# The output sums of an attention block moved from VectorE to ScalarE and GpSimd, with a later second hop of the row maxima and a new order

### What is the reference?

```python
x = x + _L0_attn_ref(xn, ...) + _L0_ffn_ref(xn, ...)
xn = _layernorm(x, axis=-1)
x = x + _L1_attn_ref(xn, ...) + _L1_ffn_ref(xn, ...)

def _L1_attn_ref(x, q_w, q_b, kv_w, kv_b, o_w, o_b):
    q = (x @ q_w + q_b)...                       # 16 heads of 16
    att = jnp.einsum('bhqd,bhkd->bhqk', q, k) * (1.0 / np.sqrt(HD))
    att = att + build_alibi_bias(NH, Tx)[None]
    att = jnp.where(causal[None, None], att, -jnp.inf)
    att = jax.nn.softmax(att, axis=-1)
    y = jnp.einsum('bhqk,bhkd->bhqd', att, v)
    return y.transpose(0, 2, 1, 3).reshape(Bx, Tx, Cx) @ o_w + o_b
```

### What does the change do?

The order in which TensorE takes the entries of its cycle is another, with the lateness of all entries higher; "out" stands 10 periods behind where it stood 7 or 8. The planner counts 8000 ns instead of 4000 between the end of a lift and the spread, and 4500 instead of 4000 from the spread to the first logits. An "out" product is copied from PSUM to `o` by ScalarE, then added to `res` by GpSimd, and `res` is stored; before, VectorE added it to the residual into `o`, and `o` was stored.

```diff
@@ CYCLE (begin, and the places of rows and out; all 73 entries are in another order)
-    ("weigh", 1, 6), ("exp", 19, 6), ("exp", 20, 6), ("max", 8, 4), ("exp", 21, 6), ("out", 0, 7), ("out", 2, 8),
-    ("out", 3, 8), ("exp", 22, 6), ("max", 17, 4), ("exp", 23, 6), ("exp", 24, 6), ("max", 6, 4), ("exp", 25, 6),
...
-    ("weigh", 6, 6), ("max", 12, 3), ("max", 13, 3), ("exp", 36, 6), ("exp", 37, 6), ("exp", 0, 5),
...
-    ("exp", 14, 5), ("exp", 15, 5), ("weigh", 0, 5), ("rows", 0, 4), ("exp", 16, 5), ("exp", 17, 5),
...
+    ("exp", 32, 9), ("exp", 33, 9), ("weigh", 6, 9), ("max", 15, 7), ("exp", 34, 9), ("exp", 35, 9),
+    ("exp", 36, 9), ("max", 18, 7), ("weigh", 7, 9), ("exp", 37, 9), ("max", 11, 6), ("max", 12, 6),
+    ("exp", 0, 8), ("exp", 1, 8), ("exp", 2, 8), ("weigh", 8, 9), ("max", 16, 6), ("exp", 3, 8), ("exp", 4, 8),
...
+    ("out", 1, 10), ("exp", 15, 8), ("max", 0, 6), ("exp", 16, 8), ("exp", 17, 8), ("out", 2, 10), ("out", 3, 10),
+    ("rows", 0, 7), ("exp", 18, 8), ("weigh", 0, 8), ("max", 10, 6), ("max", 7, 6), ("exp", 19, 8),
...
@@ plan()
-        pl.give("ACT", end + 4000, t - 0.5, ("spread", t, 0), 330)
+        pl.give("ACT", end + 8000, t - 0.5, ("spread", t, 0), 330)
...
-                ready = max(ready, pl.when("spread", t, 0) + 4000)
+                ready = max(ready, pl.when("spread", t, 0) + 4500)
...
-            pl.give("DVE", now + 165, rank, ("sum", t, x), 616, last if x == OUTS - 1 else None, "slot")
+            def copied(end, t=t, x=x):
+                pl.give("POOL", end, NG * t + 4.5, ("total", t, x), 1300, last if x == OUTS - 1 else None)
+
+            pl.give("ACT", now + 165, rank, ("sum", t, x), 530, copied)
@@ sync: the store
-                    sp.wait_ge(s_au, used[slot["out", t, OUTS - 1]])
-                    sp.dma_start(outd[t], o[:, :, :]).then_inc(s_out, 16)
+                    sp.wait_ge(s_total, OUTS * (t + 1))
+                    sp.dma_start(outd[t], res[:, :, :]).then_inc(s_out, 16)
@@ scalar
+            def copy_out(b, x, n):
+                act.wait_ge(s_a, n + 1)
+                act.wait_ge(s_shift, shifts[b, 2 * x + 1])
+                nc.scalar.copy(o[:, 2 * x:2 * x + 2, :].rearrange("p t n -> p (t n)"),
+                               abank[n % A_SLOTS][:, 0:512]).then_inc(s_ocopy, 1)
@@ vector
-            def summed(b, x, n):
-                dve.wait_ge(s_a, n + 1)
-                dve.wait_ge(s_shift, shifts[b, 2 * x + 1])
-                V.tensor_tensor(o[:, 2 * x:2 * x + 2, :].rearrange("p t n -> p (t n)"), abank[n % A_SLOTS][:, 0:512],
-                                res[:, 2 * x:2 * x + 2, :].rearrange("p t n -> p (t n)"), ALU.add).then_inc(s_au, 1)
@@ gpsimd
+            def total(b, x):
+                mine = slice(2 * x, 2 * x + 2)
+                pool.wait_ge(s_ocopy, OUTS * b + x + 1)
+                pool.tensor_tensor(res[:, mine, :], res[:, mine, :], o[:, mine, :], ALU.add).then_inc(s_total, 1)
```

More of the change, by code:

```diff
@@ L1210 @@
 CYCLE = (
-    ("weigh", 1, 6), ("exp", 19, 6), ("exp", 20, 6), ("max", 8, 4), ("exp", 21, 6), ("out", 0, 7), ("out", 2, 8),
-    ("out", 3, 8), ("exp", 22, 6), ("max", 17, 4), ("exp", 23, 6), ("exp", 24, 6), ("max", 6, 4), ("exp", 25, 6),
-    ("weigh", 2, 6), ("weigh", 3, 6), ("exp", 26, 6), ("exp", 27, 6), ("max", 18, 4), ("max", 0, 4),
-    ("exp", 28, 6), ("exp", 29, 6), ("exp", 30, 6), ("weigh", 4, 6), ("exp", 31, 6), ("exp", 32, 6),
-    ("exp", 33, 6), ("max", 15, 4), ("max", 14, 4), ("exp", 34, 6), ("exp", 35, 6), ("weigh", 5, 6),
@@ L1221 @@
-    ("exp", 14, 5), ("exp", 15, 5), ("weigh", 0, 5), ("rows", 0, 4), ("exp", 16, 5), ("exp", 17, 5),
-    ("exp", 18, 5), ("max", 3, 3), ("max", 5, 3),
+    ("exp", 32, 9), ("exp", 33, 9), ("weigh", 6, 9), ("max", 15, 7), ("exp", 34, 9), ("exp", 35, 9),
+    ("exp", 36, 9), ("max", 18, 7), ("weigh", 7, 9), ("exp", 37, 9), ("max", 11, 6), ("max", 12, 6),
+    ("exp", 0, 8), ("exp", 1, 8), ("exp", 2, 8), ("weigh", 8, 9), ("max", 16, 6), ("exp", 3, 8), ("exp", 4, 8),
+    ("exp", 5, 8), ("max", 5, 6), ("weigh", 9, 9), ("max", 9, 6), ("exp", 6, 8), ("exp", 7, 8), ("exp", 8, 8),
@@ new lines @@
+    ("out", 0, 10), ("max", 1, 6), ("exp", 9, 8), ("exp", 10, 8), ("max", 13, 6), ("weigh", 10, 9),
+    ("exp", 11, 8), ("exp", 12, 8), ("exp", 13, 8), ("weigh", 11, 9), ("max", 6, 6), ("exp", 14, 8),
+    ("out", 1, 10), ("exp", 15, 8), ("max", 0, 6), ("exp", 16, 8), ("exp", 17, 8), ("out", 2, 10), ("out", 3, 10),
+    ("rows", 0, 7), ("exp", 18, 8), ("weigh", 0, 8), ("max", 10, 6), ("max", 7, 6), ("exp", 19, 8),
+    ("exp", 20, 8), ("exp", 21, 8), ("weigh", 1, 8), ("exp", 22, 8), ("exp", 23, 8), ("max", 14, 6),
@@ L1223 @@
+    ("max", 3, 6), ("exp", 24, 8), ("exp", 25, 8), ("weigh", 2, 8), ("weigh", 3, 8), ("exp", 26, 8),
+    ("exp", 27, 8), ("exp", 28, 8), ("max", 17, 6), ("max", 2, 6), ("exp", 29, 8), ("exp", 30, 8),
+    ("weigh", 4, 8), ("weigh", 5, 8), ("max", 8, 6), ("max", 4, 6), ("exp", 31, 8),
 )
@@ L1465, in attend @@
         s_out = sem("t_out_stored")
+        s_ocopy, s_total = sem("t_out_copied"), sem("t_out_total")
         ORDER = plan()
@@ L1471, in attend @@
         first_max = [min(slot["max", t, u] for u in range(NU)) for t in range(GROUPS)]
-        used = [sum(e[0] != "rows" for e in in_slot[:n + 1]) for n in range(len(in_slot))]
+        used = [sum(e[0] == "max" for e in in_slot[:n + 1]) for n in range(len(in_slot))]
         in_ring = [e for e in ORDER["PE"] if e[0] == "exp"]
@@ L1536, in _ @@
                     if t > 0:
-                        sp.wait_ge(s_au, used[slot["out", t - 1, OUTS - 1]])
                         sp.wait_ge(s_out, 16 * t)
@@ L1554, in free_slot @@
                     pe.wait_ge(s_al, before[1] + 1)
+                elif before[0] == "out":
+                    pe.wait_ge(s_ocopy, OUTS * before[1] + before[2] + 1)
                 else:
@@ L1688, in _ @@
                     spread(t)
+                elif what == "sum":
+                    copy_out(t, x, slot["out", t, x])
                 elif what == "yhigh":
@@ L1769, in _ @@
                                         ALU.subtract).then_inc(s_ow, 1)
-                elif what == "sum":
-                    summed(t, x, slot["out", t, x])
         @block.gpsimd
@@ L1832, in _ @@
                     low(t, x)
+                elif what == "total":
+                    total(t, x)
                 elif what == "shift":
```

### Where does the old version spend its time?

The page is one execution under the profiler, slowest core; times in us unless marked ns, Lnnn a source line. Parts: engine busy times, 40 slices in busy tenths (PEclk is TensorE's granted clock), DMA queues, the critical chain, the costliest instruction groups (busy, mean ns, idle before and its releaser), DMA issues.

```text
span 2691.1 us, 56476 instructions
## 1 busy us (share of the span) xinstructions
PE 2511.4 (93%) x21670; PEld 1421.7 (53%) x21670; DVE 2209.8 (82%) x3022; ACT 1842.1 (68%) x3375; POOL 1124.2 (42%) x1436
## 2 busy tenths in 40 slices
PE   6779989999999699999999999999999999999998
PEld 4569979999998233343443434434334344343443
DVE  3468868888887889988889889888888889998882
ACT  2247867788886167777677777677677767777676
POOL 3335545555554034434334344343443434434334
PEclk9889989999999599999999999999999999999999
DMA  2014575555554766776667857667576675776662
GB/s 74 1 44 160 182 196 167 167 181 174 183 184 154 132 126 99 156 143 106 140 107 147 156 97 147 115 130 149 95 146 121 131 146 100 156 143 111 137 84 67
DMA packets 355166, 353.44 MB, mean 131 GB/s; under 512 B 112024, under 2 KB 280366, under 8 KB 354496
## 3 DMA queue, kind: packets, MB, share of 16 engines
q1 hardware_dynamic: 345794, 346.33, 58.3%
q10 hardware_dynamic: 9104, 3.51, 0.9%
HBM read 228.62 MB, written 120.06 MB: 130 GB/s over the span
## 4 chain that ended last, share of the span: by engine, by line
PE 51%; DMA 11%; ACT 3%; DVE 2%; issue 1%; ACTq 0%; POOLq 0%; POOL 0%; DVEq 0%
PE t_y L1628 19%; PE t_r L1612 19%; DMA scr_m<-t_mrows 11%; PE t_a L1570 10%; PE t_a L1595 2%; ACT t_prob L1655 2%; DVE t_mxc L1716 2%; ACT t_mrows L1664 0%; PE t_a L1582 0%; ACTq L1672 0%; POOLq L1409 0%; ACT t_yh L1680 0%; DVE t_ysw L1729 0%; DVE t_o L1746 0%; POOL t_yn L1814 0%
## 5 line engine op out<-in xcount | busy, mean ns | idle before, releaser
L1655 ACT ACTIVATE t_prob<-t_r 128x512 f32<-128x512 f32 (+1 forms) x2432 | 1216.1, 581 | 497.3 <-PE t_r L1612 405.9
L1716 DVE TENSOR_REDUCE t_mxc<-t_a 128x2 f32<-128x1024 f32 (+3 forms) x1216 | 1358.9, 1159 | 147.9 <-PE t_a L1570 132.9
L1612 PE MATMUL t_r<-t_q,t_k 109*128 109x128 bf16 (+4 forms) x4608 | 736.8, 280 | 68.9 <-ACT t_prob L1655 61.1
L1628 PE MATMUL t_y<-t_prob,t_v 128*32 128x512 f32 (+3 forms) x6144 | 623.9, 501 | 0.0
L1612 PEld LDWEIGHTS t_r<-t_q,t_k 102*128 102x128 bf16 (+1 forms) x4608 | 316.8, 99 | 471.7 <-ACT t_prob L1655 323.4
L1793 POOL TENSOR_SCALAR_AFFINE_SELECT t_prob<-t_prob 128x512 f32<-128x512 f32 x512 | 318.9, 635 | 409.9 <-ACT t_prob L1655 406.2
L1570 PE MATMUL t_a<-t_km,t_qm 63*128 63x128 bf16 (+4 forms) x4608 | 424.8, 281 | 28.4 <-DVE t_mxc L1716 19.5
L1570 PEld LDWEIGHTS t_a<-t_km,t_qm 51*128 51x128 bf16 (+1 forms) x4608 | 153.2, 96 | 412.7 <-DVE t_mxc L1716 255.5
L1814 POOL TENSOR_TENSOR t_yn<-t_ysw,t_rec 128x256 f32<-128x256 f32 x128 | 79.4, 620 | 503.1 <-DVE t_rec L1733 502.8
L1628 PEld LDWEIGHTS t_y<-t_prob,t_v 128*32 128x32 f32 x6144 | 141.7, 109 | 166.1 <-issue 111.7
L1168 POOL TENSOR_TENSOR j_part<-p_rest,j_part 128x1024 bf16<-128x1024 f32 x64 | 138.2, 2159 | 143.4 <-ACT j_part L985 143.4
(11 more groups left out here) (203 smaller groups left out, 3637.1 us busy)
## 6 DMA issues: line engine op xcount, KB each, us to landing
t_q<-scr_q SPq DMA_DIRECT2D x384, 128.0 KB
t_k<-scr_k SPq DMA_DIRECT2D x384, 128.0 KB
scr_q<-j_part SPq DMA_DIRECT2D x96, 256.0 KB, 3.4
scr_k<-j_part SPq DMA_DIRECT2D x96, 256.0 KB, 2.6
t_qm<-scr_q SPq DMA_DIRECT2D x384, 64.0 KB
t_km<-scr_k SPq DMA_DIRECT2D x384, 64.0 KB
scr_v<-j_v SPq DMA_DIRECT2D x32, 544.0 KB, 5.0
t_v<-scr_v SPq DMA_DIRECT2D x64, 272.0 KB
```

What stands on the lines that cost most here:

```text
L1612: mm = pe.matmul(ring[n % RING_BANKS][:, s * w + lo:s * w + hi], k_op[z][0:deep, h0 + s, j * P:(j + 1) * P], q_op[z][0:deep, h0 + s, q0 + ...
L1628: mm = pe.matmul(ybank[32 * h:32 * h + 32, q0 - 512 * c:q0 - 512 * c + w], v[t % BUFS][:, j, h * VW:h * VW + 32], prob[:, (NQ * t + r) % S ...
L1655: nc.scalar.activation(prob[:, q % SLOTS, h0:h0 + m, 0:w], ring[n % RING_BANKS][:, 0:m * w].rearrange("p (h n) -> p h n", h=m), ACT.Exp).t ...
L1716: V.tensor_reduce(out, data, AX.X, ALU.max, negate=True).then_inc(s_au, 1)
```

### How long did it take before?

| | value |
|---|---|
| time, median of 3 | 2677.41 us (2675.48 to 2687.61) |
| profiled execution | 2693.73 us, span 2691.1 us |
| busy over the span | TensorE 93%, VectorE 82%, ScalarE 68%, GpSimd 42% |
| window 1600 to 1900 us, busy | TensorE 289.66, VectorE 264.11, ScalarE 212.95, GpSimd 118.61 us |
| window 2200 to 2500 us, busy | TensorE 290.13, VectorE 268.89, ScalarE 218.25, GpSimd 123.13 us |
| granted TensorE clock, both windows | 0.98 and 0.99 |

### What happened to the run time?

Change in run time: -3.1%.

The kernel after takes 2598.49 us (median of 4 runs, 2590.95 to 2599.66), the kernel before 2679.25 us (median of 4): a ratio of 0.9687, 95% interval 0.9661 to 0.9714, so 3.1% or 80.8 us faster.

What follows compares the result with a forecast made beforehand. TensorE was taken to bound the attention loop, busy about 290 of 300 us. 2677 - 50 (stops) + 10 (ring waits) + 1 (end) = 2638, with some VectorE slot waits gone about 2635 us; range 2612 to 2672.

Steps and rivals of the forecast that it cites:

- one stall: ScalarE at the spread: its 87.0 us waiting for the rows' write and TensorE's 58.8 us waiting for exponentials are the same.
- 50 us off for the stops: TensorE's waits for exponentials: a spread 8 us behind the lift removes 50 of the 58.8 us.
- the charge of 10 us for the sums on ScalarE: ScalarE's 64 output copies, 40 us of work over 16 periods, add 10 us of new ring waits.
- VectorE's relief: Output sums of 692 ns each leave VectorE, which isn't the bound at 265 of 300 us.
- The last block's end: End of the kernel: grows by 0.6 + 1.3 - 0.7 = 1.2 us, counted as 1 in the sum.
- TensorE's waits for VectorE at the slots: Slots: some VectorE waits go as well, taking the forecast from 2638 to about 2635 us.
- the new order by itself: TensorE's cycle: matmul work and changes of its kind stay about the same, so the order should give nothing.
- The way to the other side: First logits: TensorE waits for the later spread's landing, 2 us a group, 64 groups, about 2695 us; slower by over 0.5%: 0.08.

### Why was the prediction wrong in size and right in direction?

**The main cause.** The kernel became 80.8 us faster (2598.49 us, where 2635 had been forecast) because ScalarE no longer blocks long enough on the write of the maxima's rows to stop TensorE: the planner puts the second hop, the spread, 8 us behind the lift instead of 4, and the write lands after 5.9 us at the median. In the trace after, the spread goes out 6.8 us behind the write at the median, and where the write takes longer ScalarE waits only briefly (0.56 us for a landing of 8.4 us). With the planner's hop numbers alone changed in the kernel before, it took 2601.78 us, 79.8 us less than the 2681.53 of before measured beside it; with them alone put back in the kernel after, it took 2707.43 us. The prediction had this mechanism: ScalarE's wait for the write and TensorE's wait for the exponentials are one stall, and most of TensorE's 58.8 us goes. ScalarE's 87.0 us of waits for the write and TensorE's waits for the exponentials are both gone from the lists after, and TensorE's whole idle time fell by 59.9 us, from 179.7 to 119.8.

**The step that failed: the sum counted only the idle time of the stops.** The prediction took 50 us off for the stops. In the profiled pair, which lies 93.7 us apart, it should have been about 60 of idle time and 34 more of busy time. The same 21670 matmuls took 2511.4 us of busy time before and 2477.6 after, since after twelve of the stops between 1000 and 2550 us the granted clock fell from 1.00 to 0.50, and the matmuls that followed ran at 1.2 GHz for several us: after a stop of 2.15 us that ended at 1548.57 us the windows show 0.50 from 1548 to 1554 us, with TensorE busy without a break from 1550 on. The clock over the span rose from 0.966 to 0.975, which is 26.6 of the 33.8 us; the other 7 are not accounted for (the ends of matmuls are modelled in the profile). The split of the gain is known for the profiled pair only, whose distance is 12.9 us more than that of the medians. The sign was in the table of the kernel before, a granted clock of 0.98 and 0.99 in windows where TensorE worked almost without a break. One or two hundredths of a window look small, but at (1 - clock) x length they are 3 to 6 us in each 300, beside some 10 us idle in the same 300.

**The second step that failed: the charge of 10 us for the sums on ScalarE.** The prediction let 64 copies, 40 us of ScalarE work, cost 10 us of new waits for the ring, the three banks between TensorE and ScalarE. With the sums put back on VectorE the kernel took 2597.15 us against 2598.49: no cost and no gain that can be measured. ScalarE, at 231.70 of 300 us in the window from 1600 us of the kernel after, had room for copies of some 0.59 us, and that window shows no TensorE idle at all. That VectorE's relief would give nothing, as the prediction said, holds by the same run. It holds only without the block: with the new order and the old hop numbers, the kernel took 2718.04 us with the sums on VectorE and 2707.43 with them moved.

**Two small terms.** The last block's end was to grow by 1.2 us. From TensorE's last start, for the rest of the last output products, to the end of the span it is 8.7 us before and also with the sums put back on VectorE, and 11.2 us after, so it grew by 2.5. And about 3 us of TensorE's waits for VectorE at the slots were to go: over the whole span these are 19.5 us in 38 waits before and 19.5 in 37 after, so nothing went.

**The order.** That the new order by itself should give nothing did not hold. With the old hop numbers it made the kernel 36.5 us slower, 2718.04 us against 2681.53, and why is open. With the later hop it makes it 4.6 us faster (2597.15 against 2601.78, sums on VectorE in both). It must be judged together with the hop.

**The way to the other side** was that a later spread leaves TensorE waiting at its group's first logits (2695 us), since only some 40 of the cycle's places lie between (41 of 74 by the list, which has 74 places and not 73). It didn't occur: in the planned order of the kernel with the later hop alone the spread stood only 6 to 11 exponentials ahead of the group's first one (13 to 16 before), and TensorE's waits for exponentials were 1.2 us in 1600 with no wait for a DMA.

### What carries over to other kernels?

Where an engine both computes and waits in order for a transfer that it issues, plan the distance between the issue and that wait from the landings seen in the trace and not from a guess. Here 4 us against a median of 5.9 blocked ScalarE for 87.0 us; a planned 8 us, 6.8 in the trace, left blocks so short that TensorE hardly stopped (2.4 us of waits for exponentials in the whole span), although the slowest write took 9.3. Distances between the two were not run. Moving the wait cost nothing here as the consumer had room behind it. Price a recurrent stop of TensorE as the idle time plus (1 - granted clock) of the stretch around it, read from the windows: here the second was about half of the first (26.6 beside 59.9 us). Don't price it from the chain on the page: there the write has 11% of the span before, some 296 us, and the end of the block gave 3.1%. Judge an order together with the delays that it will run with: the one that gained 4.6 us with the later hop was 1.3% slower with the earlier one.

### What did the runs show of the hardware that was not expected?

In the loop of the kernel before, where TensorE is over 96% busy, twelve stops of 1.4 to 3.2 us between 1000 and 2550 us were each followed by a stretch at half clock, 51 us in all: the granted clock is 0.98 to 0.99 in the two windows of the kernel before, 0.98 in both with the hop put back, and 1.00 in both in all three kernels without the block. The length of the stop doesn't decide it alone. A stop of 1.58 us that ended at 2429.43 us in the same kernel, and one of 2.67 us that ended at 1636.52 us with the hop put back, left the clock at 1.00; what tells them apart stays open. The stop of 2.15 us that ended at 1548.57 us came with about 7 us at half clock, some 6 of them with TensorE busy, of which half is lost, so the clock took more from the kernel there than the stop did.

A write of 24 KB landed after 4.1 to 9.3 us in the loop of the kernel after, and its median hardly moved between kernels (5.6 to 6.0 us in all six traces), whatever the order of the work around it. The last group's write landed after 1.4 us in every one of them; in the kernel after the DMA share at that time is 0.05, against 0.74 in the loop. That points to the traffic beside it for most of the 5.8 us; no run varied it.
